# Adding a second accumulator to the output: accumulating DRAM-to-DRAM transfers in place of loads, VectorE additions and stores

## The chip, the cores and the metric

The kernel runs on one core of a Trainium2 chip. The metric is the device time of one execution in microseconds (us), as the median of several runs. A profiled execution gives, beside its own time, the span from the first to the last recorded instruction and the trace that is read here.

## The reference

The kernel computes one transformer block over 16 sequences of 128 tokens with 256 features, in float32. The first half is attention behind a per-sequence low-rank adapted projection, added to the input. The second half is a mixture of experts behind a per-sequence linear map, added to that:

```
x = x + attention(x @ W.T + scale * (x @ A[id].T) @ Bm[id].T)
h = x @ W2[id2] + b2[id2]
scores = softmax over the 4 best of (h @ router.T + router_bias)     # 4 of 16 experts per token
x = x + sum over the 4 experts e of a token: scores[e] * (down_e((up_e(h) + 1) * gate_e(h) * sigmoid(1.702 gate_e(h))) + bias_e)
```

What matters for the change is the last sum: every one of the 2048 tokens (rows of 256 floats, 1 KB) gets four expert results, weighted, added to the row of the first half.

## The kernel before

**The first half** runs sequence by sequence. Its result rows (`x1`) are stored by SyncE to the output `out`. For each sequence the router picks four experts per token, and GpSimd scatters the token's features to four slots of a DRAM buffer `x_sorted`, which is ordered by expert in tiles of 128 rows. Between the halves, SyncE and ScalarE put filler tiles (`pad_tile`, 128 rows of 1092 B) behind each expert's rows with DRAM-to-DRAM copies (`pad_behind`, line 258).

**The second half** runs over NT = 79 tiles of 128 sorted rows. SyncE loads a tile (line 350), TensorE, ScalarE and VectorE compute the expert on it, and VectorE leaves the weighted result in one of four buffers `yb`. GpSimd then adds the 128 rows to the token rows in DRAM with one indirect accumulating DMA (`add`, line 412). Such a DMA reads the row that is there, adds, and writes it back, so two of them may not be on the way to the same rows at the same time. To let two go on at once there are two accumulators (ACCS = 2): even tiles add to `out`, which holds the first half's rows, and odd tiles add to `more_rows`, a DRAM buffer that SyncE cleared at the start. An add waits until the one before it in the same accumulator has landed (`s_added[t % ACCS]`).

**The end**, around which the change lies, joins the two accumulators. SyncE's instructions, in their written order, wait until all 40 + 39 adds have landed, then issue eight loads: for each of four stages of 512 rows, one of `out` and one of `more_rows`, into a part of SBUF that held the expert weights (`stage`, lines 356 to 361). VectorE waits for the two loads of a stage and adds them in place (line 1023). SyncE waits for each addition and stores the stage's sum to `out` (line 364), then waits for all four stores. Each engine works through its own list in order; only semaphores tie them. GpSimd's list ends with its last add.

Of the kernel before, what the change touches and what calls it, by code (L numbers as in the profile page):

```python
# [8 lines left out]
ALU = mybir.AluOpType  # L9
# [3 lines left out]
B = 16  # L13
S = 128
H = 256
# [12 lines left out]
ROWS = B * S  # L28
NT = ROWS * TOPK // 128 + E - 1
# [6 lines left out]
PLAN_AT = 4  # L36
PADROWS = 128
ACCS = 2
STAGES = 4
SB = B // STAGES  # L40


def adaln_attn_moe(nc: bass.Bass, a, out):

    ctx = ExitStack()
    with ctx:
        def sb(name, shape, dt=F32):
            return ctx.enter_context(nc.sbuf_tensor(name, shape, dt))

        def ps(name, dt=F32):  # L50
            return ctx.enter_context(nc.psum_tensor(name, [128, 512], dt))

        def sem(name):
            return ctx.enter_context(nc.semaphore(name))


        more_rows = nc.dram_tensor("more_rows", [ROWS + PADROWS, H], F32, kind="Internal").ap()
# [75 lines left out]
        We = sb("We", [128, E * WE])  # L133
# [19 lines left out]
        def halves(t):  # L153
            w = t[:].rearrange("p c n -> p (c n)")
            return [w[:, 0:H], w[:, H:2 * H]]
# [6 lines left out]
        hh = halves(W2[0])  # L162
        sg = halves(W2[1])
        yb = halves(WqT) + halves(WoT)
        stage = [We[:, i * 2 * SB * H:(i + 1) * 2 * SB * H].rearrange("p (a b h) -> p a b h", a=2, b=SB) for i in range(STAGES)]


        bank = [ps(f"bank{i}") for i in range(8)]
        SC = bank[0:4]
        PB = bank[4:6]  # L170
# [33 lines left out]
        s_pads = sem("pad_rows_behind_experts_stored")  # L204
        s_loaded = [sem(f"tile_loaded{i}") for i in range(RING)]
        s_added = [sem(f"rows_added{i}") for i in range(ACCS)]
        s_sum_in = [sem(f"sums_loaded{i}") for i in range(STAGES)]
        s_sum_done = sem("sums_done")
        s_sum_out = sem("sums_stored")
        names = ("xgT_ready xgT_done gu_ready gub_done gclip_done uclip_done sig_done glu_done "  # L210
                 "hh_done hhT_ready hhT_done y_ready yb_done").split()
        f = {n: sem(n) for n in names}

        def wait(eng, s, value):

            if not isinstance(value, int) or value > 0:
                eng.wait_ge(s, value)

        def stand_alone(eng, *waits):


            for s, v in waits:
                wait(eng, s, v)
            eng.sem_inc(s_passed, 1)

        def steps(eng, lo, hi, full_lo, full_hi, body):


            for t in range(lo, full_lo):
                body(t, t % 2, t // 2)  # L230
            with eng.Fori(0, (full_hi - full_lo) // 2) as j:
                for u in range(2):
                    body(j * 2 + (full_lo + u), (full_lo + u) % 2, j + (full_lo + u) // 2)
            for t in range(full_hi, hi):
                body(t, t % 2, t // 2)

        def planned(engine, row, k, back, n, top):

            _, v = nc.values_load_multi_w_load_instructions(
                plan[0:1, bass.ds(k * RING + (row * 128 + PLAN_AT - back), n)], engines=(engine,), min_val=0, max_val=top,  # L240
                skip_runtime_bounds_check_because="the plan keeps its numbers in this range")
            return v
# [15 lines left out]
        def pad_behind(eng, engine, lo, hi):  # L258

            eng.wait_ge(s_first_pad, 1)  # L260
            _, v = nc.values_load_multi_w_load_instructions(
                first_pad[0:1, lo:hi], engines=(engine,), min_val=0, max_val=TCOLS * 128 - 128,
                skip_runtime_bounds_check_because="a count is at most the rows kept for an expert less 128")
            for i in range(hi - lo):
                eng.dma_start(x_sorted[bass.ds(v[i], 128)], a["pad_tile"]).then_inc(s_pads, 16)

        def within(t, off, n=B):

            return not isinstance(t, int) or 0 <= t + off < n
# [5 lines left out]
        def _(sp):  # L275
# [77 lines left out]
                load(j + 1)  # L353
            load(NT // RING)

            by_stage = [r[0:ROWS].rearrange("(n b p) h -> n p b h", b=SB, p=128) for r in (out, more_rows)]
            sp.wait_ge(s_added[0], 16 * ((NT + 1) // 2))
            sp.wait_ge(s_added[1], 16 * (NT // 2))
            for n in range(STAGES):
                for w in range(ACCS):  # L360
                    sp.dma_start(stage[n][:, w], by_stage[w][n]).then_inc(s_sum_in[n], 16)
            for n in range(STAGES):
                sp.wait_ge(s_sum_done, n + 1)
                sp.dma_start(by_stage[0][n], stage[n][:, 0]).then_inc(s_sum_out, 16)
            sp.wait_ge(s_sum_out, 16 * STAGES)


        @block.gpsimd
        def _(pool):
            pool.memset(zrow[:], 0.0).then_inc(s_init, 1)  # L370
            pool.wait_ge(s_first, 32)
            pool.wait_ge(s_qv, 48)

            def residual(b, par, half):
                wait(pool, s_late[par], (half + 1) * 48)
                if isinstance(b, int) and b == 0:
                    pool.wait_ge(s_pad, 32)
                wait(pool, z["x1_done"], b)
                pool.tensor_tensor(out=xb[:], in0=xrow[par][:], in1=bo[:], op=ALU.add).then_inc(z["xb_done"], 1)

            def mask_k(b):

                wait(pool, z["k_done"], b + 1)
                wait(pool, z["scores_ready"], b * G)
                for c in range(C):
                    pool.tensor_tensor(out=kM[:, c], in0=kT[:, c, :].unsqueeze(1).broadcast_to([128, CH, S]),  # L386
                                       in1=kmask[:].unsqueeze(2).broadcast_to([128, CH, S]), op=ALU.mult)\
                        .then_inc(z["km_done"], 1)

            def scatter(b, bp):  # L390
                stand_alone(pool, (z["slotrow_done"], b + 1), (z["token_done"], b + 1), (z["gate_done"], b + 1))
                for j in range(TOPK):
                    pool.indirect_dma_start(  # L393
                        out=x_sorted, out_offset=bass.IndirectOffsetOnAxis(ap=slot_row[bp][:, j:j + 1], axis=0),
                        in_=x2[bp][:], in_offset=None).then_inc(s_scattered[bp], 16)

            def step(i, par, half):
                if within(i, -1):
                    residual(i - 1, 1 - par, half if par else half - 1)
                if within(i, 1):  # L400
                    mask_k(i + 1)
                if within(i, -2):
                    scatter(i - 2, par)

            steps(pool, -1, B + 2, 3, B - 1, step)


            for par in range(2):
                pool.wait_ge(s_x1_stored[par], 16 * (B // 2))
            pool.wait_ge(s_pad, 32)  # L410

            def add(t):

                stand_alone(pool, (f["yb_done"], t + 1), (s_added[t % ACCS], t // ACCS * 16))
                pool.indirect_dma_start(  # L415
                    out=(out, more_rows)[t % ACCS], out_offset=bass.IndirectOffsetOnAxis(ap=xg[t % RING][:, H:H + 1].bitcast(I32), axis=0),
                    in_=yb[t % 4][:], in_offset=None, compute_op=ALU.add).then_inc(s_added[t % ACCS], 16)

            for t in range(NT):
                add(t)  # L420


        @block.tensor
# [360 lines left out]
        def _(dve):  # L784
# [177 lines left out]
            n = [0]  # L962
# [55 lines left out]

            tile_steps(dve, mybir.EngineType.DVE, (NT - 1) // RING, NT + 2, tstep)

            for n in range(STAGES):
                dve.wait_ge(s_sum_in[n], 16 * ACCS)
                dve.tensor_tensor(out=stage[n][:, 0], in0=stage[n][:, 0], in1=stage[n][:, 1], op=ALU.add).then_inc(s_sum_done, 1)


PLAN_TILES = 12
PLAN = 13
# [69 lines left out]
```

## Time and profile before

| | |
|---|---|
| time, median of 3 runs | 578.91 us (578.73 to 579.76) |
| the profiled execution's own time | 577.89 us |
| its span | 576.1 us |
| TensorE busy | 533.1 us (93% of the span) |
| VectorE busy | 412.2 us (72%) |
| GpSimd busy | 261.8 us (45%) |
| moved by DMA | 75.52 MB, mean 131 GB/s |

The page gives shares of the whole span. The end of the kernel is a stage of its own with other limits, so it is read from the chain of waits, from a table of busy times by stage, and from the DMA view of short stretches. In that view the DMA line and the GB/s line divide the stretch that was asked for into 40 equal slices. Bytes of an accumulating transfer are counted once.

### The profile page before, as it was taken

The page shows a single profiled execution, that of the slowest core. Times are in us where ns is not written, and L with a number is a line of the kernel's source. Part 1 is how long each engine was busy: PE and PEld are TensorE (multiplying, and loading weights), DVE is VectorE, ACT ScalarE, POOL GpSimd, SP SyncE. Part 2 cuts the span into 40 slices and gives each one's busy share as a digit, 9 for nine tenths or more (in the row PEclk, how much of TensorE's full clock was granted, in tenths as well). Part 3 has the DMA queues.
Part 4 walks back from the last instruction along what each step waited for, and adds up shares of the span by engine and source line. Part 5 has one row for each costly group of instructions (what it writes and reads, how often), then busy time and mean ns, then how long its engine had stood idle before and what let it go on. Part 6 is the DMA issues. An engine that isn't in the chain of part 4 may idle for free.

```text
span 576.1 us, 11761 instructions
## 1 busy us (share of the span) xinstructions
PE 533.1 (93%) x2832; PEld 343.7 (60%) x2833; DVE 412.2 (72%) x1122; ACT 251.7 (44%) x817; POOL 261.8 (45%) x196
## 2 busy tenths in 40 slices
PE   9999999999999999999967999999999999999910
PEld 4676666776666677666523666666666666666500
DVE  0667877777787777788523888888878888788812
ACT  2665565566556556656202333333333333333300
POOL 2321555444455544445530555555455455554530
PEclk9999999999999999999987999999999999999965
DMA  6923554344555434445262355455545554555359
GB/s 209 324 76 130 179 179 140 109 152 136 177 178 169 138 114 150 140 166 166 70 215 78 67 96 88 82 93 93 85 89 90 94 93 81 91 94 94 55 137 330
DMA packets 55160, 75.52 MB, mean 131 GB/s; under 512 B 8530, under 2 KB 45906, under 8 KB 54866
## 3 DMA queue, kind: packets, MB, share of 16 engines
q1 hardware_dynamic: 40434, 54.84, 30.9%
q0 software_dynamic: 14448, 19.31, 18.3%
q10 hardware_dynamic: 256, 1.12, 0.6%
q8 instruction: 9, 0.15, 0.1%
q14 instruction: 13, 0.11, 0.1%
HBM read 49.39 MB, written 28.23 MB: 135 GB/s over the span
## 4 chain that ended last, share of the span: by engine, by line
PE 87%; DMA 4%; DVE 3%; issue 2%; SPq 1%; ACTq 1%; ACT 1%; POOL 0%; DVEq 0%; POOLq 0%
PE bank L652 24%; PE bank L667 11%; PE bank L519 9%; PE bank L536 6%; PE bank L503 6%; PE bank L526 5%; PE bank L496 4%; PE bank L645 3%; PE bank L660 3%; PE bank L444 3%; PE bank L458 2%; PE bank L428 2%; PE bank L497 2%; PE bank L510 2%; DMA We<-more_rows 1%
## 5 line engine op out<-in xcount | busy, mean ns | idle before, releaser
L652 PE MATMUL bank<-We,PT 128*128 x316 | 150.3, 598 | 0.0
L386 POOL TENSOR_TENSOR kM<-kT,small 128x1024 f32<-128x1024 f32 x32 | 60.1, 1898 | 130.1 <-ACT kT L717 130.1
L704 ACT ACTIVATE P<-P,nmax 128x128 f32<-128x128 f32 x256 | 92.1, 393 | 46.6 <-DVE nmax L803 46.5
L996 DVE TENSOR_TENSOR P<-bank,be 128x512 f32<-128x512 f32 x79 | 54.5, 690 | 46.2 <-PE bank L652 44.4
L667 PE MATMUL bank<-We,PT 128*128 x316 | 81.5, 381 | 1.5 <-ACT PT L776 1.5
L763 ACT ACTIVATE PT<-bank 128x256 f32<-128x256 f32 x79 | 30.4, 384 | 116.6 <-PE bank L645 116.6
L652 PEld LDWEIGHTS bank<-We,PT 128*128 128x128 f32 x316 | 54.4, 192 | 38.3 <-issue 38.3
L393 POOL DMA_INDIRECT x_sorted<-x,slot_row x64 | 63.8, 997 | 28.3 <-issue 16.3
L519 PE MATMUL bank<-kM,qT 128*128 128x512 f32 x128 | 64.0, 605 | 0.0
L667 PEld LDWEIGHTS bank<-We,PT 128*128 128x128 f32 x316 | 54.0, 190 | 7.0 <-issue 3.0
L772 ACT ACTIVATE W<-P 128x256 f32<-128x256 f32 x79 | 32.9, 416 | 56.5 <-DVE P L999 56.5
L415 POOL DMA_INDIRECT out_rows<-WqT,kM x20 | 32.1, 1604 | 47.9 <-DVE WqT L1006 45.7
L711 ACT ACTIVATE PT<-bank 128x512 f32<-128x512 f32 x64 | 37.9, 592 | 28.9 <-PE bank L526 26.8
L415 POOL DMA_INDIRECT out_rows<-WoT,kM x20 | 32.1, 1606 | 33.1 <-DVE WoT L1006 30.3
L645 PEld LDWEIGHTS bank<-small,kM 128*128 128x128 f32 x140 | 19.7, 143 | 44.0 <-issue 43.2
L803 DVE TENSOR_REDUCE nmax<-P 128x4 f32<-128x512 f32 x64 | 43.8, 684 | 1.7
L415 POOL DMA_INDIRECT more_rows<-WqT,kM x20 | 31.5, 1575 | 28.0 <-DVE WqT L1006 25.4
L798 DVE TENSOR_TENSOR P<-bank,patterns 128x512 f32<-128x512 f32 x64 | 43.3, 676 | 0.4 <-PE bank L519 0.4
L536 PE MATMUL bank<-PT,vpad 128*32 128x128 f32 x512 | 40.4, 279 | 0.8 <-ACT PT L711 0.8
L526 PE MATMUL bank<-small,P 128*128 128x128 f32 x256 | 39.5, 277 | 0.1
L1011 DVE SCALAR_TENSOR_TENSOR W<-W,kM,P 128x256 f32<-128x256 f32 x70 | 33.9, 485 | 2.8 <-ACT W L772 0.8
L1016 DVE SCALAR_TENSOR_TENSOR W<-P,W 128x256 f32<-128x256 f32 x79 | 33.6, 425 | 2.7
(118 smaller groups left out, 860.0 us busy)
## 6 DMA issues: line engine op xcount, KB each, us to landing
We<-in_experts SPq DMA_DIRECT2D x16, 768.0 KB, 5.1
kM<-x_sorted SPq DMA_DIRECT2D x70, 136.5 KB, 2.3
be<-in_expert_biases SPq DMA_DIRECT2D x16, 384.0 KB, 6.0
W<-in_W SPq DMA_DIRECT2D x16, 256.0 KB
more_rows<-xb SPq DMA_DIRECT2D x1, 2176.0 KB, 9.2
xT<-in_xT SPq DMA_DIRECT2D x16, 128.0 KB
xrow<-in_x SPq DMA_DIRECT2D x16, 128.0 KB
b<-in_b SPq DMA_DIRECT2D x16, 128.0 KB
```

The source lines that it names most:

```text
L386: pool.tensor_tensor(out=kM[:, c], in0=kT[:, c, :].unsqueeze(1).broadcast_to([128, CH, S]), in1=kmask[:].unsqueeze(2).broadcast_to([128, C ...
L393: pool.indirect_dma_start(out=x_sorted, out_offset=bass.IndirectOffsetOnAxis(ap=slot_row[bp][:, j:j + 1], axis=0), in_=x2[bp][:], in_offse ...
L415: pool.indirect_dma_start(out=(out, more_rows)[t % ACCS], out_offset=bass.IndirectOffsetOnAxis(ap=xg[t % RING][:, H:H + 1].bitcast(I32), a ...
L519: pe.matmul(SC[g][:], qT[:, c, :], kM[:, c, n:n + GH, :].rearrange("p e t -> p (e t)"), start=True, stop=True).then_inc(z["scores_ready"], 1)
L526: m = pe.transpose(PB[g % 2][:, n * S:(n + 1) * S], P[:, g, n, :], ident[:])
L536: m = pe.matmul(PB[g % 2][at_row:at_row + 2 * HD, 0:S], v, PT[g % 2][:, n, :], start=(n % 2 == 0), stop=(n % 2 == 1))
L652: m = pe.matmul(GU[par][:], xgT[par][:, c * 128:(c + 1) * 128], We[:, bass.ds(e * WE + c * 2 * D, 2 * D)], start=(c == 0), stop=(c == C - 1))
L667: m = pe.matmul(YB[par][:, 0:H], hhT[par][:, c * 128:(c + 1) * 128], We[:, bass.ds(e * WE + (C * 2 * D + c * H), H)], start=(c == 0), stop ...
L704: m = act.activation(P[:, g, n, :], P[:, g, n, :], ACT.Exp, bias=nmax[:, g, n:n + 1], accum_out=summed)
L798: dve.tensor_tensor(out=P[:, g], in0=SC[g][:].rearrange("q (h t) -> q h t", h=GH), in1=causal.rearrange("q (h t) -> q h t", h=GH), op=ALU. ...
L803: dve.tensor_reduce(out=nmax[:, g], in_=P[:, g], axis=AX.X, op=ALU.max, negate=True).then_inc(z["max_done"], 1)
L996: dve.tensor_tensor(out=g2, in0=GU[par][:], in1=be[:, bass.ds(expert(0) * BE, 2 * D)], op=ALU.add)\
```

## The change

The eight loads, four VectorE additions and four stores go, with their staging tiles and semaphores. GpSimd, after its last add, waits for all adds in both accumulators and issues four accumulating DMAs, each of which adds 512 rows of `more_rows` to the same rows of `out`, DRAM to DRAM. Each side of such a DMA is written as 128 x 1024 floats, with at most 8192 B to a descriptor. GpSimd then waits for the four.

```diff
-STAGES = 4
-SB = B // STAGES
+PIECES = 4
+PIECE_ROWS = ROWS // PIECES
...
-        stage = [We[:, i * 2 * SB * H:(i + 1) * 2 * SB * H].rearrange("p (a b h) -> p a b h", a=2, b=SB) for i in range(STAGES)]
...
@@ block.sync, its end
-            by_stage = [r[0:ROWS].rearrange("(n b p) h -> n p b h", b=SB, p=128) for r in (out, more_rows)]
-            sp.wait_ge(s_added[0], 16 * ((NT + 1) // 2))
-            sp.wait_ge(s_added[1], 16 * (NT // 2))
-            for n in range(STAGES):
-                for w in range(ACCS):
-                    sp.dma_start(stage[n][:, w], by_stage[w][n]).then_inc(s_sum_in[n], 16)
-            for n in range(STAGES):
-                sp.wait_ge(s_sum_done, n + 1)
-                sp.dma_start(by_stage[0][n], stage[n][:, 0]).then_inc(s_sum_out, 16)
-            sp.wait_ge(s_sum_out, 16 * STAGES)
...
@@ block.gpsimd, its end
+            pool.wait_ge(s_added[0], 16 * ((NT + 1) // 2))
+            pool.wait_ge(s_added[1], 16 * (NT // 2))
+            for n in range(PIECES):
+                rows = slice(n * PIECE_ROWS, (n + 1) * PIECE_ROWS)
+                pool.dma_start(out[rows].rearrange("(a b) h -> a (b h)", a=128), more_rows[rows].rearrange("(a b) h -> a (b h)", a=128),
+                               accum_op=ALU.add, max_dma_last_dim=8192).then_inc(s_sum_out, 16)
+            pool.wait_ge(s_sum_out, 16 * PIECES)
...
@@ VectorE's steps, their end
-            for n in range(STAGES):
-                dve.wait_ge(s_sum_in[n], 16 * ACCS)
-                dve.tensor_tensor(out=stage[n][:, 0], in0=stage[n][:, 0], in1=stage[n][:, 1], op=ALU.add).then_inc(s_sum_done, 1)
```

## Rows read from the trace of the kernel before

**Rows 1.** The page: span, TensorE's busy time, and shares of the chain by engine.

```profile
span 576.1 us, 11761 instructions
...
PE   533.1 (93%) x2832; PEld 343.7 (60%) x2833; DVE 412.2 (72%) x1122; ACT 251.7 (44%) x817; POOL 261.8 (45%) x196
...
PE 87%; DMA 4%; DVE 3%; issue 2%; SPq 1%; ACTq 1%; ACT 1%; POOL 0%; DVEq 0%; POOLq 0%
```

**Rows 2.** Chain of waits, 551 to 577: start us, us, what.

```profile
551.32 0.22 POOLq L46
551.54 3.72 DMA out_rows<-WoT,kM
...
555.28 0.42 SPq L361
...
561.96 8.41 DMA We<-more_rows
570.37 0.02 issue
570.39 1.23 DVE We L1023
```

**Rows 3.** Table by stage: stretch, length, busy times of engines, clock, DMA share, GB/s.

```profile
core 0: us, PE busy (x) PEld busy (x) DVE busy (x) ACT busy (x) POOL busy (x), PEclk, DMA share, GB/s
...
551.54:555.28 3.74, 0.00 (x0) 0.00 (x0) 0.00 (x0) 0.00 (x0) 1.56 (x1) 0.60 0.50 66
555.28:563.24 7.96, 0.00 (x0) 0.00 (x0) 1.23 (x1) 0.00 (x0) 0.00 (x0) 0.50 0.82 266
563.24:570.39 7.15, 0.00 (x0) 0.00 (x0) 2.45 (x3) 0.00 (x0) 0.00 (x0) 0.50 1.09 362
570.39:576.10 5.71, 0.00 (x0) 0.00 (x0) 1.22 (x1) 0.00 (x0) 0.00 (x0) 0.50 0.79 278
```

**Rows 4.** DMA view, 555.3 to 576.1; last row 574.5 to 576.1, by 0.04 us.

```profile
DMA packets 6336, 6.29 MB, mean 303 GB/s; under 512 B 192, under 2 KB 6336, under 8 KB 6336
...
GB/s 205 154 154 179 179 179 154 128 128 102 77 102 102 51 51 26 51 51 51 26 0 0 0 0 0 0 0 0 0 0 0 0 0 0 0 0 0 0 0 0
```

**Rows 5.** Instructions by line: the removed ones (duration ns min/median/max, first and last start).

```profile
L361 SPq DMA_DIRECT2D We<-out_rows x4: 417/658/2823, 555.3 to 559.1; - x4
L361 SPq DMA_DIRECT2D We<-more_rows x4: 501/652/1279, 555.8 to 562.0; - x4
...
L364 SPq DMA_DIRECT2D out_rows<-We x4: 380/380/1357, 563.3 to 571.6; - x4
...
L1023 DVE TENSOR_TENSOR We<-We x4: 1225/1226/1226, 560.2 to 570.4; 128x1024 f32<-128x1024 f32 x4
```

**Rows 6.** The same for GpSimd's scattered adds and plain scatters.

```profile
L415 POOL DMA_INDIRECT more_rows<-WqT,kM x20: 1554/1569/1602, 320.7 to 549.2; - x20
L415 POOL DMA_INDIRECT out_rows<-WoT,kM x20: 1557/1606/1666, 323.8 to 551.5; - x20
...
L393 POOL DMA_INDIRECT x_sorted<-x,slot_row x64: 964/976/1143, 60.5 to 294.3; - x64
```

**Rows 7.** DMA view, 551.0 to 555.3: slices of 0.1075 us.

```profile
GB/s 0 0 0 86 67 95 200 171 191 219 124 67 0 0 0 0 0 0 0 0 0 0 0 0 38 95 76 95 105 124 143 171 115 124 95 38 0 0 0 0
```

**Rows 8.** The page, DMA queues: the one that holds eight filler copies alone.

```profile
q10 hardware_dynamic: 256, 1.12, 0.6%
```

**Rows 9.** DMA view within two adds: 549.7 to 550.1, then 551.6 to 552.1.

```profile
DMA packets 74, 0.08 MB, mean 189 GB/s; under 512 B 0, under 2 KB 74, under 8 KB 74
q0 software_dynamic: 74, 0.08, 119.3%
...
DMA packets 90, 0.09 MB, mean 184 GB/s; under 512 B 0, under 2 KB 90, under 8 KB 90
q0 software_dynamic: 90, 0.09, 115.0%
```

**Rows 10.** DMA view of the filler copies: 292.0 to 301.6, then 298.0 to 301.2.

```profile
q1 hardware_dynamic: 247, 1.04, 38.0%
q10 hardware_dynamic: 255, 1.12, 35.0%
q0 software_dynamic: 192, 0.56, 15.6%
...
q10 hardware_dynamic: 110, 0.47, 42.5%
q1 hardware_dynamic: 99, 0.41, 37.8%
q0 software_dynamic: 58, 0.15, 14.5%
```

More of the change, by code:

```diff
@@ L206, in adaln_attn_moe @@
         s_added = [sem(f"rows_added{i}") for i in range(ACCS)]
-        s_sum_in = [sem(f"sums_loaded{i}") for i in range(STAGES)]
-        s_sum_done = sem("sums_done")
         s_sum_out = sem("sums_stored")
```

## The prediction

> **What bounds the kernel now.** I read the page first, then the chain of waits over the end, then a table of stages, then the DMA view of single stretches. On the page TensorE is busy for 93% of the span and carries 87% of the chain [rows 1]; nothing in the change touches a matmul, so only what comes after the last one can move. In the chain of waits the last scattered add starts on GpSimd at 551.54 and lands 3.72 us later; from 555.28 the path is SyncE's load issues, then a load's landing until 570.37, then one VectorE addition [rows 2]. The table by stage says what limits this end: TensorE, ScalarE and GpSimd do nothing after 555.28, VectorE works for a few microseconds, and the DMA engines are 0.82, 1.09 and 0.79 busy [rows 3]. So the tail from 555.28 to the end of the span at 576.1, 20.8 us, is a DMA stage: 6336 packets with 6.29 MB (4.19 MB loaded, 2.10 MB stored), at 303 GB/s over the whole of it and 362 GB/s in its densest part [rows 3, 4]. The last bytes move at about 575.3, and the span ends 0.8 us after [rows 4].
>
> **What is removed.** Eight loads, four VectorE additions of 1.23 us, four stores [rows 5] and the waits between them: all 20.8 us of the tail, since nothing else runs there. The additions cost little by themselves (they lie beside loads and stores; only the last one stands in the chain). What they cost is that the sum crosses the DMA engines three times: in, in, and out.
>
> **What is added.** After the last scattered add GpSimd waits for both semaphores, which opens at the same landing as SyncE's wait does now, and issues four accumulating transfers of 512 rows, 0.52 MB each. Nothing is queued behind GpSimd's new waits but these four issues, and nobody waits for GpSimd but the end of the program. SyncE and VectorE simply end earlier. In order:
>
> *Wait to issue.* Before the last add GpSimd's queue took 0.22 us to get from its wait to the DMA [rows 2]. I take 0.25.
>
> *Issue to first byte.* The trace has no plain accumulating transfer from GpSimd. Nearest are the scattered adds, 1.57 to 1.61 us of issue for 128 rows, and the plain scatters, 0.98 us [rows 6]. The last add was issued at 551.54 and its first bytes move in slice 25 of 40 of the stretch 551.0 to 555.3, so at about 553.64 [rows 7]: 2.1 us from the start of the issue. I take 2.1 for the first of the four; the low end, with a plain scatter's issue, is 0.6 less. The other three issues, 1.6 us and a gap of 0.3 each, lie beside the 2.8 us that a piece then takes to move, so they cost nothing; they would show if a piece moved in under 1.9 us.
>
> *Packets.* How are 128 x 1024 floats cut? The filler tiles are also a DRAM-to-DRAM copy of a contiguous block, 128 rows of 1092 B, and eight of them made 256 packets with 1.12 MB in queue 10 [rows 8]: if half of the packets are the 4-byte semaphore counts, 128 carry data, 16 to a transfer, 8.7 KB each. The rows were merged. With the cap of 8192 B a piece should become 64 packets of 8 KB, 4 on each engine.
>
> *The movement.* This is the term that decides. Accumulating packets of 1 KB ran, with all engines at work, at 184 and 189 GB/s (bytes added, counted once) [rows 9]; that is half of the 362 GB/s of the plain loads and stores [rows 3], as if destination and addend were both read through the same side of the engine. At 187 GB/s the 2.10 MB take 11.2 us. Bounds: if the second read cost nothing, 362 GB/s give 5.8 us. From the other side, here both reads and the write are in DRAM, while the scattered adds take their addend from SBUF. The filler copies are DRAM to DRAM: in 298.0 to 301.2 they moved 0.88 MB (275 GB/s in and as much out) beside 0.15 MB of scatter, so DRAM served some 597 GB/s in all [rows 10]; three passes of 2.10 MB at that rate take 10.5 us, no more than the engines need. If instead reads alone are held to those 275 GB/s, 4.19 MB take 15.3 us, and to the 225 GB/s of the whole filler stretch (2.16 MB in 9.6 us) [rows 10], 18.6 us. I take 11.2, since an accumulating row is nearer than a copying one; the ends are 5.8 and 18.6.
>
> *The end.* From the last byte to the end of the span as now, 0.8 us.
>
> **The sum.** 0.25 + 2.1 + 11.2 + 0.8 = 14.4 us (14.35) in place of 20.8: 6.4 us less. The profiled execution took 577.89 us for a span of 576.1; it would become 571.5. The median of the runs shown, 578.91 us, lies 1.0 above that execution, so the forecast there is 572.5 us. Inside the forecast I count movement of 9 to 15.3 us, that is 570.3 to 576.6.
>
> **The rivals.**
>
> *The second read is free (movement 5.8 us).* Then 9.0 us in place of 20.8, and 567.1 us. For it: the loads reach 362 GB/s. Against it: two separate adds both settle at half of that [rows 9].
>
> *DRAM reads hold it back.* Filler copies lost pace while they shared DRAM with scatters; if an engine that reads and writes DRAM gets no more than 225 GB/s of reads, the two reads per byte take 18.6 us, the new tail is 21.8 us, 1.0 more than now, and the time 579.9: no change that can be told. For it: the filler stretch as a whole. Against it: its second part, at 275 [rows 10], and that all fillers read the same 137 KB. The Trainium skill, "DMA: Bandwidth & Descriptors", section "Latency and other measured facts", has a full rate of 207 to 214 GB/s per direction for copies between HBM tensors; by it the two reads would take an estimated 19.6 to 20.3 us and the kernel would end some 2 us slower. The trace agrees with it only for the stretch as a whole (225), not for its later part (275).
>
> *Each packet pays its latency (slower).* The last add moved 128 rows of 1 KB, 0.131 MB, between 553.64 and about 554.87 [rows 7], 1.23 us, where 187 GB/s would need 0.70: 0.53 us went on the first packets, which wait for the destination's read. If the engine can't start the next 8 KB packet until the last has been written, all 16 on each engine pay that: 11.2 + 8.5 = 19.7 us, and 28.2 if the addend's read from DRAM costs as much again. Taken half-way, 23.9 us, the new tail is 27.1 us and the time 585.2. It decides from 0.48 us a packet on, where the movement passes 18.8 us and the loss 1.2 us. For it: the very slow start of that add. Against it: its later packets and the plateaus of the other adds, which pay nothing of the kind [rows 9].
>
> *The rows are not merged.* If descriptors stay 1 KB, the movement is the same but GpSimd writes 512 rows a piece: four times 1.58, 6.3 us, and 25.3 us for the four, with the first wait, the last landing and the end about 28 us: 586 us. Against it: the merged filler copies [rows 8].
>
> **How the numbers follow.** A measurement of this kernel can tell about 0.2%, 1.2 us, from no change. Chances: forecast 0.65 (0.63 of it faster, 0.02 no change); second read free 0.06; DRAM reads 0.12 (0.03 faster, 0.06 no change, 0.03 slower); latency per packet 0.12 (0.01 no change, 0.11 slower); not merged 0.05. That makes faster 0.72, same 0.09, slower 0.19. The range 568.5 to 580.5 holds the forecast's own range, DRAM reads, and the mild end of the latency case; it leaves out the free read and the worse ends, some 0.19.
>
> **What would show it.** In the changed kernel's profile: four direct DMA issues on GpSimd from about 555.5, each of 1 to 1.6 us with no wait between them; first bytes near 557.7; some 256 packets of 8 KB in queue 0 after that, and no queue 1 traffic; bytes added at about 187 GB/s, level from piece to piece; a span near 569.7. Packets of 1 KB or issues of 6 us would show the last rival; a rate near 110 GB/s DRAM reads, and a rate below that with gaps between an engine's packets, latency. Wrong altogether would be any difference before 555.

## The result and the profile after

The changed kernel takes 576.09 us (median of 5, 575.96 to 576.35) beside 578.91: a ratio of 0.9947, 95% interval 0.9935 to 0.9959. It is 2.8 us faster; 6.4 had been forecast. The direction was right and the size was wrong.

The profiled execution of the changed kernel took 576.35 us for a span of 574.5. The page of the changed kernel, span and DMA queues:

```profile
span 574.5 us, 11745 instructions
...
q1 hardware_dynamic: 34098, 48.55, 28.8%
q0 software_dynamic: 14768, 21.41, 21.7%
```

The same two queues on the page of the kernel before, and the DMA view of the changed kernel from 556.7 to 574.5, which holds the four transfers alone:

```profile
q1 hardware_dynamic: 40434, 54.84, 30.9%
q0 software_dynamic: 14448, 19.31, 18.3%
...
DMA packets 320, 2.10 MB, mean 118 GB/s; under 512 B 64, under 2 KB 64, under 8 KB 64
```

Queue 1 lost 6.29 MB and 6336 packets, the whole old tail [rows 4]; queue 0 gained 2.10 MB in 320 packets: 256 with data, 8 KB each, and 64 small ones, 16 to a transfer, read here as the semaphore counts. The rows were merged. The chain of waits of the changed kernel over the end (start us, us, what) answers to [rows 2]:

```profile
552.60 3.83 DMA out_rows<-WoT,kM
556.42 0.29 issue
556.71 3.26 POOL out_rows L409 x4
```

It stops at 559.97, though the span ends at 574.5: the last 14.5 us have no piece in the chain, and that silence is the first thing to notice. The table by stage, cut where the first packet of the four transfers starts and the last one ends (columns as in [rows 3]), shows what lies there:

```profile
556.42:558.28 1.86, 0.00 (x0) 0.00 (x0) 0.00 (x0) 0.00 (x0) 1.57 (x3) 0.50 0.00 0
558.28:569.17 10.89, 0.00 (x0) 0.00 (x0) 0.00 (x0) 0.00 (x0) 1.69 (x3) 0.50 0.96 193
569.17:574.50 5.33, 0.00 (x0) 0.00 (x0) 0.00 (x0) 0.00 (x0) 0.00 (x0) 0.50 0.00 0
```

The transfers move from 558.28 to 569.17 (the DMA view books a packet's bytes where it starts, so there the last 8 KB stand some 0.6 us earlier). After them there are 5.33 us in which no engine computes and no byte moves. What is there is a sequencer's instruction, which no busy time counts; in this trace it shows only in the list of instructions of line 46, where the program's block ends (duration ns min/median/max, first and last start us):

```profile
L46 POOLq COMPARE_BRANCH  x1: 41/41/41, 569.5 to 569.5; - x1
L46 POOLq DRAIN  x1: 4603/4603/4603, 569.7 to 569.7; - x1
L46 SPq EVENT_SEMAPHORE  x1: 17/17/17, 574.5 to 574.5; - x1
```

GpSimd sees its four transfers landed, then runs a DRAIN of 4.60 us, and only then do all engines meet. The kernel before has the same instruction. In the same list of the kernel before it stands at another place:

```profile
L46 POOLq DRAIN  x1: 7388/7388/7388, 551.3 to 551.3; - x1
L46 SPq COMPARE_BRANCH  x1: 38/38/38, 575.7 to 575.7; - x1
L46 SPq DRAIN  x1: 7/7/7, 575.8 to 575.8; - x1
```

There it began at 551.32, before the last add's issue began on GpSimd (551.54), and ended at 558.71, beside SyncE's loads. The first line of [rows 2], which the prediction read as the way from GpSimd's wait to its DMA, was the beginning of this DRAIN.

### The profile page after: what moved, and what is told of

Same layout as the page of the kernel before. It is cut to its first block, busy times and chain, and to the rows that moved or that the text cites. A ratio compares the mean times of both kernels' runs of the same rounds, so it can differ in the third digit from the quotient of the medians.

```text
span 574.5 us, 11745 instructions
## 1 busy us (share of the span) xinstructions
PE 530.6 (92%) x2828; PEld 343.4 (60%) x2833; DVE 407.1 (71%) x1118; ACT 251.6 (44%) x817; POOL 264.9 (46%) x200
## 4 chain that ended last, share of the span: by engine, by line
PE 87%; DMA 3%; DVE 2%; issue 2%; ACTq 1%; ACT 1%; SPq 1%; POOL 1%; DVEq 0%; POOLq 0%
PE bank L643 24%; PE bank L658 11%; PE bank L510 9%; PE bank L527 6%; PE bank L494 6%; PE bank L517 5%; PE bank L487 4%; PE bank L636 3%; PE bank L651 3%; PE bank L435 3%; PE bank L449 2%; PE bank L488 2%; PE bank L501 2%; PE bank L419 1%; PE bank L477 1%
## 5 line engine op out<-in xcount | busy, mean ns | idle before, releaser
L376 POOL DMA_INDIRECT x_sorted<-x,slot_row x64 | 63.8, 997 | 28.3 <-issue 16.7
L636 PE MATMUL bank<-small,kM 128*128 128x128 f32 x140 | 27.5, 279 | 9.3 <-DMA kM<-x_sorted 8.9
```

Source lines behind the costliest of these rows:

```text
L376: pool.indirect_dma_start(out=x_sorted, out_offset=bass.IndirectOffsetOnAxis(ap=slot_row[bp][:, j:j + 1], axis=0), in_=x2[bp][:], in_offse ...
L636: m = pe.transpose(XTB[par][:, c * 128:(c + 1) * 128], xg[slot][:, c * 128:(c + 1) * 128], ident[:])
```

## The experiments

A transfer that GpSimd issues is called software-issued here (queue 0 on the page). In the first expectation theory A is that DRAIN takes its time from its own start, whatever is moving; theory B is that DRAIN is held until the software-issued transfers have landed, and takes its time after that. The later expectations use the letters for theories of their own.

**SyncE waits for the transfers, GpSimd doesn't.**

```diff
@@ SyncE, after load(NT // RING)
+            sp.wait_ge(s_sum_out, 16 * PIECES)
@@ GpSimd, its end
-            pool.wait_ge(s_sum_out, 16 * PIECES)
```

> The changed kernel, but SyncE instead of GpSimd waits for the four accumulating transfers. Theory A (GpSimd's DRAIN at the end of its list takes some 4.6 us from its own start, whatever is still moving, and only GpSimd's wait puts it behind the last landing): DRAIN starts near 560, right after the fourth issue, ends near 565 beside the transfers, and the span ends 0.8 us after the last bytes; 4.3 to 4.6 us less than the changed kernel, a median near 571.6 us. Theory B (DRAIN is held until the software-issued transfers have landed and then takes its 4.6 us): it ends where it ends now, and the time stays near 576.1 us.

574.33 us beside 577.97 for the kernel before, measured together: ratio 0.9930, interval 0.9917 to 0.9944. Line 46 in this run:

```profile
L46 POOLq DRAIN  x1: 14969/14969/14969, 558.3 to 558.3; - x1
L46 SPq COMPARE_BRANCH  x1: 38/38/38, 569.6 to 569.6; - x1
```

and its DMA view from 568.0 to 573.5 (slices of 0.1375 us):

```profile
GB/s 60 357 417 119 60 0 0 0 0 0 0 0 0 0 0 0 0 0 0 0 0 0 0 0 0 0 0 0 0 0 0 0 0 0 0 0 0 0 0 0
```

DRAIN started early, as A had it, and then lasted 14.97 us, to about 573.3. The last packets start in the slice that ends at 568.69 and take 0.6 us, and SyncE has seen the landing at 569.6. A falls. B holds in its first half: DRAIN outlasts the transfers, here by some 4 us, whoever waits for them. From the last add's landing (556.77) to the end are 16.7 us, 1.4 less than in the changed kernel, and 1.1 of that stands after the last byte (4.2 us in place of 5.3). By the ratios the gain over the changed kernel is about 1 us, with intervals that overlap, so it isn't shown beyond noise.

**The kernel before, with GpSimd made to wait.**

```diff
             for t in range(NT):
                 add(t)
+            pool.wait_ge(s_sum_out, 16 * STAGES)
```

> The kernel before, with nothing but a wait added: GpSimd waits for the four stores before it ends. Theory A: its DRAIN, 7.4 us beside the loads in the kernel before, now starts after the last store and is in the open: 4.4 us more, some 583.3 us. Theory B (the DRAIN's length comes from the accumulating transfers themselves, which this kernel doesn't have at its end): DRAIN under 1 us, and the time within 1 us of the kernel before.

582.84 us beside 577.97: ratio 1.0083, interval 1.0068 to 1.0099, 4.9 us slower. Line 46 in this run:

```profile
L46 SPq DRAIN  x1: 7/7/7, 576.5 to 576.5; - x1
L46 POOLq DRAIN  x1: 4277/4277/4277, 576.5 to 576.5; - x1
```

SyncE's DRAIN takes 7 ns, GpSimd's 4.28 us, though its last software transfer (the last add, 551.65 + 3.60) had landed 21 us before. So the cost doesn't come from the new transfers: the kernel before pays it too as soon as its GpSimd comes last. This expectation's A gave about the right number (583.3), and its B (without accumulating transfers at the end, a DRAIN under 1 us) is wrong. What both runs allow: DRAIN ends some 4 us after its own start or some 4 us after the last software-issued bytes, whichever is later.

**Copies in place of additions.** As the first experiment, without the addition, so that part of the sum is left out:

```diff
-                               accum_op=ALU.add, max_dma_last_dim=8192).then_inc(s_sum_out, 16)
+                               max_dma_last_dim=8192).then_inc(s_sum_out, 16)
```

> As the first of these runs, but the four transfers copy and don't add, so the second accumulator overwrites the first (this part of the sum is left out). Theory A (the second read through the engine is what halves the pace): 8 KB packets at about half of the 0.61 us of an adding one, movement of 5 to 6 us where the adding transfers took 10.9, and an end 5 us earlier than in the first run. Rival (DRAM limits: a copy between DRAM tensors gets no more than the 225 GB/s of the filler stretch): movement 9 to 10 us, an end at most 1 to 2 us earlier.

One run: 569.84 us, span 568.0. The DMA view of this run from 556.9 to 563.9, which holds the four copies (slices of 0.175 us), and then of 558 to 562 alone:

```profile
GB/s 421 281 140 281 374 140 609 187 562 328 375 515 328 562 234 328 328 421 468 328 281 421 328 421 234 515 281 421 281 374 374 187 94 47 421 0 47 47 0 0
DMA packets 320, 2.10 MB, mean 300 GB/s; under 512 B 64, under 2 KB 64, under 8 KB 64
...
DMA packets 231, 1.51 MB, mean 377 GB/s; under 512 B 47, under 2 KB 47, under 8 KB 47
```

and of the changed kernel, from 560 to 568:

```profile
DMA packets 256, 1.70 MB, mean 213 GB/s; under 512 B 48, under 2 KB 48, under 8 KB 48
```

The copies keep 377 GB/s once they run, the additions 213. Over 16 engines that is 8192 B in 0.35 us and in 0.62 us. The movement took some 6.9 us in place of 10.9 in the changed kernel and some 10.3 in the first experiment. The rival, a copy held to 225 GB/s, is refuted. Nor is the sum of all DRAM traffic what limits the additions: copies read and write 2 x 377 = 754 GB/s, additions 3 x 213 = 639. The second read, or the addition itself, makes a packet take 1.8 times as long; the runs don't tell these two apart. A limit of DRAM reads alone is not excluded by this run, since copies read 377 GB/s and additions 2 x 213 = 426; the next run bears on it.

The expected 5 to 6 us of movement were missed, mostly at the end: the 0.21 MB from 562.15 on, where only some engines still move, took 1.7 us, where 377 GB/s would need 0.6. The slower first 1.05 us cost another 0.3. From the last add's landing (555.36) to the end are 12.6 us, 4.1 less than in the first experiment, where 5 had been expected.

**Descriptors of 1 KB.**

```diff
-                               accum_op=ALU.add, max_dma_last_dim=8192).then_inc(s_sum_out, 16)
+                               accum_op=ALU.add, max_dma_last_dim=1024).then_inc(s_sum_out, 16)
```

> As the first of these runs, but at most 1024 B to a descriptor: 2048 packets of 1 KB in place of 256 of 8 KB. Theory A (engines are held by two reads and a small cost per packet): packets of 1 KB every 0.082 us on an engine as in the scattered adds, movement 10.5 to 11 us, the same end within 1 us. Rival (GpSimd writes descriptors at the scattered adds' pace, 1.58 us for 128 rows): issues of 6.3 us a piece, 25 us in all, an end some 14 us later than in the first run.

One run: 576.29 us, span 574.5, beside 573.5 in the first experiment. GpSimd's four issues in this run, and the DMA view from 558.0 to 570.4:

```profile
L411 POOL DMA_DIRECT2D out_rows<-more_rows x4: 1106/1660/2267, 556.4 to 558.3; - x4
...
GB/s 40 135 145 175 195 192 201 195 188 182 195 202 195 192 198 205 192 175 178 188 192 192 198 201 198 192 182 188 192 198 202 198 198 195 205 162 60 30 10 7
DMA packets 2112, 2.10 MB, mean 169 GB/s; under 512 B 64, under 2 KB 2112, under 8 KB 2112
```

Of the 2112 packets 2048 carry data, now all under 2 KB. All four issues end by 560.6, so the rival's 25 us are refuted: the 512 descriptors of a plain transfer took GpSimd 1.1 to 2.3 us, where a scattered add takes 1.6 for 128 [rows 6]. The movement took about 12.1 us, 1.2 more than in the changed kernel and 1.8 more than in the first experiment, so the expected 10.5 to 11 us, and the same end within 1 us, were missed: from the last add's landing (556.06) to the end are 18.4 us in place of 16.7. Once level, the pace is 175 to 205 GB/s, near the 184 and 189 of the scattered adds with packets of the same size [rows 9], although these read only one of their two sources from DRAM. That speaks against DRAM reads as the limit of the additions.

The DRAINs of these two runs, the copies' first, fit what the runs before allowed:

```profile
L46 POOLq DRAIN  x1: 10832/10832/10832, 556.9 to 556.9; - x1
...
L46 POOLq DRAIN  x1: 16669/16669/16669, 557.6 to 557.6; - x1
```

They end at 567.7 and 574.3, each some 4 us after its run's last bytes (563.9 and 570.3).

**The changed kernel without DRAIN.**

```diff
-        block = ctx.enter_context(nc.Block())
+        block = ctx.enter_context(nc.Block(no_gpsimd_drain=True))
```

> The changed kernel with GpSimd's DRAIN left out of the end of the program (an option of the block; GpSimd still waits for its four transfers). Theory B, refined by the runs so far (DRAIN ends some 3.9 us after the last software-issued landing or 4.3 to 4.6 us after its own start, and in the changed kernel nothing hides that): the span ends 0.8 to 0.9 us after the last bytes, 4.4 us less than the changed kernel, some 7 us less than the kernel before: ratio near 0.988, a median near 571.7 us beside 578.9. Rival (the 4.6 us is a wait for the transfers' writes to settle that the end barrier shows anyway): no gain over the changed kernel, ratio near 0.995.

571.62 us beside 579.34 for the kernel before, measured together: ratio 0.9871, interval 0.9854 to 0.9887, 7.7 us less. Line 46 in this run has no GpSimd DRAIN; all that it has of GpSimd, and the DMA view from 560 to 570 (slices of 0.25 us):

```profile
L46 POOLq EVENT_SEMAPHORE  x2: 17/17/17, 569.7 to 569.8; - x2
...
L46 POOLq COMPARE_BRANCH  x1: 41/41/41, 569.5 to 569.5; - x1
...
GB/s 295 229 33 459 33 262 262 0 492 33 360 164 0 492 33 328 197 0 492 33 328 197 33 459 33 328 197 131 360 33 393 131 229 295 0 0 0 0 0 0
```

The last packets start in the slice that ends at 568.5, so with 0.6 us each they end by 569.1, and the span ends at 569.9: 0.8 us, the prediction's last term. The rival, a wait that the end shows anyway, is refuted. This version is faster than both kernels.

**The kernel before without DRAIN**, the same edit there.

> The kernel before with GpSimd's DRAIN left out in the same way. Theory B: that DRAIN ended at 558.7, 17 us before the end, beside SyncE's loads and stores, so leaving it out changes nothing: within 0.3% of the kernel before. Rival (the end of any program is shorter without it): 3 to 4 us less.

579.14 us beside 579.34, ratio 0.9998, interval 0.9987 to 1.0008: nothing. In the kernel before DRAIN was wholly covered, as this expectation's theory had it; its rival is refuted.

## Why the prediction was wrong in size

Step by step, from the landing of the last add to the end of the span, in us:

| step | predicted | changed kernel | without DRAIN |
|---|---|---|---|
| wait to issue | 0.25 | 0.29 | 0.29 |
| issue to first byte | 2.1 | 1.57 | 1.55 |
| movement | 11.2 | 10.9 | 10.5 |
| last byte to end | 0.8 | 5.3 | 0.8 |
| sum | 14.4 | 18.1 | 13.1 |
| kernel before | 20.8 | 20.8 | 20.8 |
| difference | -6.4 | -2.7 | -7.7 |

**The step that failed** is "The end. From the last byte to the end of the span as now, 0.8 us." It was carried over from an end in which SyncE was last. With GpSimd last, its DRAIN stands in the open: 4.6 us that had been hidden. The prediction had asked what the removed work had covered only for computing engines ("nothing else runs there"); the old tail covered a sequencer instruction that is not counted as busy. "Nobody waits for GpSimd but the end of the program" names the place, and gives it no price. Two runs show the cause from both sides: DRAIN put in the open in the kernel before costs 4.9 us, DRAIN taken out of the changed kernel gives 4.9 back by the medians (7.7 less than the kernel before in place of 2.8; 4.4 by the two ratios) and 5.0 in the tail (13.1 in place of 18.1): 4.5 of that after the last byte, where DRAIN's 4.6 us stood, and 0.4 in the movement, which differs as much between other runs (10.3 to 10.9).

That 576.09 us still lies inside the stated range, and inside the 570.3 to 576.6 of the forecast itself, is luck: that width was meant for a movement of up to 15.3 us, and what filled it was an end of 5.3 us that had been put at 0.8.

**The movement** was right: bytes added at 187 GB/s were expected and 193 measured over the whole movement (213 at its best), close to the pace of the scattered adds [rows 9], though their addend comes from SBUF. The reason given, a second read through the engine, fits the copies, which ran 1.8 times as fast; no run tells the second read from the addition itself. The Trainium skill, "Collectives: The Full Stack", section "The bandwidth ceiling: the fold count and why AG ≠ RS ≠ AR", says of collectives that a reduce-scatter runs at about half the rate of an all-gather because the add in the DMA engine needs two source reads. The runs here agree roughly: 213 to 377, a factor of 0.57.

**The issue** was priced too high. GpSimd's four issues in the changed kernel, of which the first is the shortest:

```profile
L409 POOL DMA_DIRECT2D out_rows<-more_rows x4: 852/1234/1667, 556.7 to 558.3; - x4
```

64 descriptors of 8 KB took 0.85 us for the first transfer and not the 1.6 of a scattered add [rows 6]. From the issue's start to the first byte that made 1.57 us in place of 2.1, 0.5 us less.

**The rivals.** The free second read is refuted (213 GB/s, not the 362 of the loads). DRAM reads held to 225 or 275 GB/s are refuted: the additions themselves read 2 x 213 = 426 GB/s, the copies 377. The Trainium skill's 207 to 214 GB/s per direction for copies between HBM tensors ("DMA: Bandwidth & Descriptors", section "Latency and other measured facts") was measured on tiles whose rows lie 512 KiB or more apart, which the prediction didn't say; the copies here are contiguous, and ran at 377 GB/s with 8 KB a packet. The slow pace of the filler copies [rows 10] belongs to that stretch and isn't the limit of every DRAM-to-DRAM copy; what slowed them was not tried. A latency of 0.5 us paid by every packet is refuted: it would have made some 1.2 us of each 8 KB packet, and at 213 GB/s over 16 engines a packet takes 0.62 us. Rows that aren't merged are refuted by the packets. None of the rivals was the thing that happened; the missing one was "the engine that now ends last has an end of its own".

**Before the tail** the forecast was of no difference. The profiled executions differ by 1.15 us there (the last add landed at 556.42 and not 555.27). It isn't shown to be the change's: landings of the last add in the other executions were 555.25 and 556.10 with the tail of before, and 555.36 to 556.77 with the new one, so the two overlap. This difference explains why the spans of the two profiled executions differ by only 1.6 us where the tails differ by 2.7 and the medians by 2.8.

**Open**: what DRAIN does in its 4 us, and whether that grows with the number of software-issued transfers. At the start of the kernel before, before any of them, GpSimd's DRAIN took 0.19 us:

```profile
L1087 POOLq DRAIN  x1: 189/189/189, 0.3 to 0.3; - x1
```

But every later DRAIN of GpSimd in these runs came after more than 140 such transfers. What DRAIN secures for a program that leaves it out no run here shows.

## What to carry to other kernels

When a change moves the last work from one engine to another, price the new last engine's own way out, and look for sequencer instructions: no busy time counts them, and the chains here showed a DRAIN of 4 to 17 us for about 1 us or less, or not at all. A work stage that is removed takes its cover with it, also the cover over instructions that seemed free. Where a chain of waits stops short of the span's end, list the instructions after its last piece by line before anything else is explained.

## What the runs showed of the hardware

GpSimd's DRAIN at the end of the program took 4.3 to 4.6 us when it started after all landings, and when it started earlier it ended about 4 us after the last software-issued bytes (3.8 us in the kernel before, 558.71 against 554.87 [rows 7]). Before any software-issued transfer it took 0.19 us. SyncE's took 7 ns where SyncE came last.

An accumulating DRAM-to-DRAM transfer ran at 213 GB/s of added bytes on 16 engines with 8 KB a packet, a copy of the same shape at 377; with 1 KB a packet the addition kept 175 to 205.
